# Output projection of the first attention in three products of rounded parts, for tiles 2 to 7

### What is the reference?

```python
x = x + attn0(layernorm(x))            # tokens 4 x 256, D = 256
#   inside attn0 (16 heads, 128 columns each, chunks of 64 tokens):
#   out = out.transpose(0, 1, 3, 2, 4).reshape(B, L, nh * d)     # 1024 tokens x 2048
#   out = out * silu(hs @ og_w.T)
#   return out @ o_w.T + o_b                                      # 2048 -> 256
x = x + context_attn0(layernorm(x))    # similarity with a context, softmax
x = x + ffn0(layernorm(x))
x = x + attn1(layernorm(x))
x = x + context_attn1(layernorm(x))
x = x + moe1(layernorm(x))
```

### Which lines change?

For tiles 2 to 7, `outT` and `o_w` are each split in a float32r rounded part and a float32r remainder, and each head's product becomes three: rounded x rounded, rounded x remainder, remainder x rounded. Tiles 0 and 1 stay as they were.

- The parts of `o_w`: ScalarE copies the rounded part in four pieces of four heads; VectorE subtracts for the remainder in four pieces of 128x1024, placed between its work for the last head.
- The parts of `outT`: for each of the 12 half tiles ScalarE copies 128x1024 into one of three buffers; VectorE subtracts for the first halves, GpSimd for the second halves, in place over `outT`.
- VectorE's turn of the context latent (`lat`) stands behind the addition of tiles 0 and 1 now, and `ln_rows` is cut in its two parts with a subtraction between them.
- The new buffers lie over memory that the loads of `wkc`, `a_w` and `e_sdn` fill, so these three are issued only after tile 7; the order of the other loads is kept.

The diff without the hunks on memory, on the new semaphores and the one where only a count of loads changes:

```diff
@@ -651,20 +671,20 @@
             for dst, src in ((f_w1[:], "f_w1"), (f_b1[:], "f_b1"), (f_w2[:], "f_w2"), (f_sel[:], "f_sel"), (f_v, "f_v"), (f_u, "f_u")):
                 sp.dma_start(dst, a[src]).then_inc(ld_3, 16)
             sp.dma_start(f_b2[:, :], a["f_b2"].partition_broadcast(P)).then_inc(ld_3, 16)
-            for dst, src in ((a_w, "a_w"), (a_b, "a_b"), (a_par, "a_par"), (a_ow, "a_ow"), (e_gate, "e_gate")):
+            for dst, src in ((a_b, "a_b"), (a_par, "a_par"), (a_ow, "a_ow"), (e_gate, "e_gate")):
                 sp.dma_start(dst[:], a[src]).then_inc(ld_4, 16)
             for dst, src in ((aob_row, "aob"), (e_rev, "e_rev")):
                 sp.dma_start(dst[:, :], a[src].partition_broadcast(P)).then_inc(ld_4, 16)
 
-            sp.dma_start(e_sdn[:], a["e_sdn"]).then_inc(ld_s, 16)
-            sp.wait_ge(outT_ok, 2 * H0)
-            sp.dma_start(wkc, a["wkc"]).then_inc(ld_a, 16)
             sp.wait_ge(o_mm, NT)
             for dst, src in ((qr_T, "qr_T"), (kr_T, "kr_T")):
                 sp.dma_start(dst, a[src]).then_inc(ld_g, 16)
-            sp.dma_start(wq, a["wq"]).then_inc(ld_a, 16)
+            for dst, src in ((wkc, "wkc"), (wq, "wq")):
+                sp.dma_start(dst, a[src]).then_inc(ld_a, 16)
+            sp.dma_start(a_w[:], a["a_w"]).then_inc(ld_aw, 16)
             for dst, src in ((kc_kv, "kc_kv"), (wo_T, "wo_T")):
                 sp.dma_start(dst, a[src]).then_inc(ld_p, 16)
+            sp.dma_start(e_sdn[:], a["e_sdn"]).then_inc(ld_s, 16)
             sp.wait_ge(wp_ok, HP2)
             sp.dma_start(rope, a["rope"]).then_inc(ld_t, 16)
             sp.wait_ge(al_ok, KT * 6)
...
@@ -735,12 +755,25 @@
                 pool.wait_ge(xs_ve, b + 1)
                 nc.gpsimd.tensor_tensor(x_v[:, 1, :], x_v[:, 0, :], half[:, 0:TB], ALU.pow).then_inc(xs_pw, 1)
 
+            def out_rest_last(t):
+
+                i, at = 2 * (t - 2) + 1, slice(t * P, t * P + P)
+                pool.wait_ge(out_rounded, i + 1)
+                nc.gpsimd.tensor_tensor(out_lo[:, H0 // 2:H0, at], outT[:, H0 // 2:H0, at], out_hi[:, i % 3].bitcast(F32),
+                                        ALU.subtract).then_inc(out_rest[1], 1)
+
+            out_rest_last(2)
             ln_power(1, 0)
+            out_rest_last(3)
+            out_rest_last(4)
             ln_power(1, 1)
             similarity_power(0)
+            out_rest_last(5)
             ln_power(2, 0)
             similarity_power(1)
+            out_rest_last(6)
             ln_power(1, 2)
+            out_rest_last(7)
             ln_power(2, 1)
             similarity_power(2)
             ln_power(1, 3)
...
@@ -1055,11 +1088,23 @@
                     head_rows(2 * i + j, j, 2, i)
             scale_of(H0 - 1, 1, 1)
             weigh_keys(H0 - 1, 1)
+            v.wait_ge(gate_mm, 2 * H0)
+            for n in range(4):
+                v.wait_ge(ow_rounded, n + 1)
+                of_heads = slice(4 * n, 4 * n + 4)
+                nc.vector.tensor_tensor(ow_lo_first[:, of_heads, :] if n < 3 else ow_lo_last[:, :, :], o_w[:, of_heads, :],
+                                        ow_hi[:, of_heads, :].bitcast(F32), ALU.subtract).then_inc(ow_rest, 1)
             for n in range(2):
                 mask_scores(H0 - 1, 1, n)
             for n in range(2):
                 gate_out(H0 - 1, 1, n)
 
+            def out_rest_first(t):
+
+                i, at = 2 * (t - 2), slice(t * P, t * P + P)
+                v.wait_ge(out_rounded, i + 1)
+                nc.vector.tensor_tensor(out_lo[:, 0:H0 // 2, at], outT[:, 0:H0 // 2, at], out_hi[:, i % 3].bitcast(F32),
+                                        ALU.subtract).then_inc(out_rest[0], 1)
 
             v.wait_ge(ld_k, 16 * 3)
             hf = XC // 2
...
@@ -1067,12 +1112,6 @@
             sin_b, cos_b = [w.unsqueeze(1) for w in (sin_k, cos_k)]
             nc.vector.tensor_tensor(rot_b[:, :, :, 0:hf], ctx_b[:, :, :, hf:XC], sin_b[:, :, :, 0:hf].broadcast_to([P, B, TB, hf]), ALU.mult)
             nc.vector.tensor_tensor(rot_b[:, :, :, hf:XC], ctx_b[:, :, :, 0:hf], sin_b[:, :, :, hf:XC].broadcast_to([P, B, TB, hf]), ALU.mult)
-            link(nc.vector.tensor_tensor(lat_b, ctx_b, cos_b.broadcast_to([P, B, TB, XC]), ALU.mult))
-            link(nc.vector.tensor_tensor(lat[:, :, :], lat[:, :, :], rot_k, ALU.add))
-            for j in range(2):
-                ins = nc.vector.tensor_copy(lat2[:, :, j * XC:j * XC + XC], lat[:, :, :])
-            ins.then_inc(lat_ok, 1)
-
             def similarity(b):
 
                 n = b % 2
...
@@ -1159,23 +1198,40 @@
                 add_out(TB * b + 1)
                 v.wait_ge(o_read, TB * b + TB)
 
+            out_rest_first(2)
             v.wait_ge(x_bias, 1)
             add_both(0)
-            ln_rows(1, 0)
-            add_both(1)
-            ln_rows(1, 1)
+            link(nc.vector.tensor_tensor(lat_b, ctx_b, cos_b.broadcast_to([P, B, TB, XC]), ALU.mult))
+            link(nc.vector.tensor_tensor(lat[:, :, :], lat[:, :, :], rot_k, ALU.add))
+            for j in range(2):
+                ins = nc.vector.tensor_copy(lat2[:, :, j * XC:j * XC + XC], lat[:, :, :])
+            ins.then_inc(lat_ok, 1)
+            ln_stats(1, 0)
+            out_rest_first(3)
+            ln_apply(1, 0)
+            add_out(2)
+            out_rest_first(4)
+            add_out(3)
+            v.wait_ge(o_read, 4)
+            ln_stats(1, 1)
+            out_rest_first(5)
+            ln_apply(1, 1)
             v.wait_ge(ld_2, 32)
             similarity(0)
             add_out(4)
             attend_context(0)
-            ln_rows(2, 0)
+            ln_stats(2, 0)
+            out_rest_first(6)
+            ln_apply(2, 0)
             similarity(1)
             add_out(5)
             v.wait_ge(o_read, 6)
-            ln_rows(1, 2)
+            ln_stats(1, 2)
+            out_rest_first(7)
+            ln_apply(1, 2)
             attend_context(1)
             ln_rows(2, 1)
-            v.wait_ge(ld_4, 16 * 7)
+            v.wait_ge(ld_4, 16 * 6)
             nc.vector.tensor_scalar(a_bs[:, 0:2], a_b[:, 0:2], D1 ** -0.5, None, ALU.mult)
             nc.vector.tensor_scalar(a_bs[:, 2:4], a_b[:, 2:4], a_par[:, 0:1], None, ALU.mult)
             nc.vector.tensor_scalar(a_bs[:, 4:6], a_b[:, 2:4], a_par[:, 1:2], None, ALU.mult).then_inc(a_bias, 1)
...
@@ -1578,8 +1634,22 @@
                     head_columns(2 * i + j, j, 2, True)
             head_columns(H0 - 2, 0, 2, True)
             head_columns(H0 - 1, 1, 2, False)
+            act.wait_ge(ld_o, 16)
+            for n in range(4):
+                nc.scalar.copy(ow_hi[:, 4 * n:4 * n + 4, :], o_w[:, 4 * n:4 * n + 4, :]).then_inc(ow_rounded, 1)
             for n in (2, 3):
                 columns(H0 - 1, n)
+
+            def out_round(i):
+
+                t, part = 2 + i // 2, i % 2
+                if i >= 3:
+                    act.wait_ge(o_half if part else o_mm, t - 2 if part else t - 1)
+                nc.scalar.copy(out_hi[:, i % 3], outT[:, H0 // 2 * part:H0 // 2 * part + H0 // 2, t * P:t * P + P]).then_inc(out_rounded, 1)
+
+            act.wait_ge(outT_ok, 2 * H0)
+            for i in range(3):
+                out_round(i)
 
             def latent_turned(n):
 
...
@@ -1644,13 +1714,22 @@
                     keep_fused(i)
 
             turned = bank[7]
+            out_round(3)
             ln_columns(1, 0, turned)
+            out_round(4)
             context_out(0)
+            out_round(5)
+            out_round(6)
             ln_columns(1, 1, turned)
+            out_round(7)
             context_exp(0)
             context_out(1)
+            out_round(8)
+            out_round(9)
             ln_columns(2, 0, turned)
+            out_round(10)
             context_exp(1)
+            out_round(11)
             hidden(0)
             ranks(0, 0)
             ln_columns(1, 2, turned)
...
@@ -2070,9 +2149,16 @@
 
             def out_tile(t, part):
 
-                if t >= 2 and part == 0:
+                if part == 0:
                     pe.wait_ge(o_read, t - 1)
-                out_heads(t, H0 // 2 * part, H0 // 2 * part + H0 // 2)
+                pe.wait_ge(ow_rest, 4)
+                pe.wait_ge(out_rest[part], t - 1)
+                i, at = 2 * (t - 2) + part, slice(t * P, t * P + P)
+                for h in range(H0 // 2 * part, H0 // 2 * part + H0 // 2):
+                    rounded = out_hi[:, i % 3, h % (H0 // 2), :]
+                    for m, (out_part, w_part) in enumerate(((rounded, ow_hi[:, h, :]), (rounded, ow_lo(h)), (out_lo[:, h, at], ow_hi[:, h, :]))):
+                        ins = mm(bank[t % 2][:, 0:D], out_part, w_part, start=(h == 0 and m == 0), stop=(h == H0 - 1 and m == 2))
+                ins.then_inc(o_mm if part else o_half, 1)
 
             def ffn_hidden(b):
 
...
@@ -2303,7 +2389,8 @@
             fuse_next(18, 19)
             ffn_out(3)
             fuse_next(20, 27)
-            pe.wait_ge(ld_4, 16 * 7)
```

(10 more changed lines are left out.)

### What did one profiled run look like?

How to read it: one execution, slowest core, us unless ns; L and a number is a source line. 1 busy time by engine, 2 the same in 40 slices (tenths; PEclk the granted TensorE clock), 3 DMA queues, 4 the chain that set the end, 5 groups by cost and what they waited for, 6 DMA issues and landing times.

```text
span 883.2 us, 18807 instructions
## 1 busy us (share of the span) xinstructions
PE 849.5 (96%) x6660; PEld 711.5 (81%) x6660; DVE 593.6 (67%) x1627; ACT 477.8 (54%) x1568; POOL 357.0 (40%) x304
## 2 busy tenths in 40 slices
PE   4999999999999999999999999999999999999997
PEld 4889999999998788887676666677777768899997
DVE  6577677777774385643656777776667754488887
ACT  3665665666652012434987782666667564533332
POOL 2234343443331010103656595767786664620000
PEclk9999999999999999999999999999999999999999
DMA  5111111110134101610000000000200010000000
GB/s 140 34 34 65 35 35 63 33 65 33 58 121 154 72 1 52 259 36 1 1 2 1 1 2 1 1 1 1 96 1 28 21 49 1 1 2 13 13 12 12
DMA packets 12378, 34.20 MB, mean 39 GB/s; under 512 B 2810, under 2 KB 7866, under 8 KB 11298
## 3 DMA queue, kind: packets, MB, share of 16 engines
q1 hardware_dynamic: 12322, 33.47, 11.1%
HBM read 32.41 MB, written 1.05 MB: 38 GB/s over the span
## 4 chain that ended last, share of the span: by engine, by line
PE 80%; DVE 9%; ACT 4%; POOL 3%; issue 3%; DMA 1%; SPq 0%; DVEq 0%; POOLq 0%
PE bank L1950 15%; PE bank L2379 6%; PE bank L2492 6%; PE bank L2066 6%; PE bank L1962 5%; PE bank L2418 4%; PE bank L2450 3%; PE bank L2442 3%; PE bank L2573 3%; PE bank L2431 3%; PE bank L1973 3%; PE bank L2196 2%; PE bank L2003 2%; PE bank L1988 2%; PE bank L2338 2%
## 5 line engine op out<-in xcount | busy, mean ns | idle before, releaser
L714 POOL TENSOR_TENSOR norm<-norm,half 128x8 f32<-128x8 f32 x32 | 52.5, 1642 | 133.9 <-DVE norm L939 133.9
L1950 PE MATMUL bank<-W_hi,H_hi 128*128 128x384 f32 x256 | 94.6, 369 | 1.6 <-DVE H_lo L923 0.7
L810 POOL TENSOR_TENSOR work<-work,l_rc 128x512 f32<-128x512 f32 x64 | 65.2, 1041 | 61.8 <-DVE l_rc L1303 61.8
L1950 PE MATMUL bank<-W_lo,H_hi 128*128 128x384 f32 x256 | 86.9, 339 | 0.0
L1950 PE MATMUL bank<-W_hi,H_lo 128*128 128x384 f32 x256 | 86.6, 338 | 0.0
L1785 ACT ACTIVATE work<-bank,l_nm 128x256 f32<-128x256 f32 x128 | 58.9, 473 | 41.6 <-DVE l_nm L1297 41.1
L766 POOL TENSOR_TENSOR work<-work,a_rc 128x512 f32<-128x512 f32 x64 | 65.3, 1042 | 39.5 <-DVE a_rc L1233 39.3
L1527 ACT ACTIVATE sq_out<-work 128x128 f32<-128x128 f32 x128 | 38.6, 302 | 55.4 <-DVE work L988 53.2
L1297 DVE TENSOR_REDUCE l_nm<-bank 128x2 f32<-128x512 f32 x64 | 41.2, 686 | 38.3 <-PE bank L2431 38.3
L1229 DVE TENSOR_REDUCE a_nm<-bank 128x2 f32<-128x512 f32 x64 | 43.0, 674 | 33.4 <-PE bank L2325 33.1
L691 POOL TENSOR_TENSOR ln_r<-ln_var,half 128x2 f32<-128x2 f32 x24 | 16.8, 698 | 117.1 <-DVE ln_var L890 116.8
(11 more groups left out here) (277 smaller groups left out, 2554.9 us busy)
## 6 DMA issues: line engine op xcount, KB each, us to landing
HN<-in_w_head SPq DMA_DIRECT2D x14, 512.0 KB, 3.3
work<-in_qkv_b SPq DMA_DIRECT2D x16, 192.0 KB, 3.4
o_w<-in_o_w SPq DMA_DIRECT2D x1, 2048.0 KB, 10.1
big<-in_wq SPq DMA_DIRECT2D x1, 2048.0 KB, 11.7
o_w<-in_wo_T SPq DMA_DIRECT2D x1, 2048.0 KB, 16.9
big<-in_e_gu SPq DMA_DIRECT2D x1, 2048.0 KB, 7.7
work<-in_wkc SPq DMA_DIRECT2D x1, 1536.0 KB, 6.4
big<-in_qr_T SPq DMA_DIRECT2D x1, 1536.0 KB, 6.4
```

The lines of the kernel that those rows point to most:

```text
L714: nc.gpsimd.tensor_tensor(norm[:, 1, a, :], norm[:, 0, a, :], half[:, 0:NT], ALU.pow).then_inc(ss_pow, 1)
L810: nc.gpsimd.tensor_tensor(l_p[:, n], l_p[:, n], l_rc[:, n, :].unsqueeze(2).broadcast_to([P, TB, S]), ALU.mult).then_inc(lp_ok, 1)
L1950: ins = mm(PJ[t % 3][:, 0:3 * D0], x_part[:, k, cols], w_part[:, j, k, 0:3 * D0], start=(k == 0 and m == 0), stop=(k == KT - 1 and m == 2))
```

### How fast was the old version?

| | |
|---|---|
| time, median of 3 | 884.57 us (883.17 to 885.33) |
| time of the profiled execution | 884.98 us |
| span of the profile | 883.2 us |
| TensorE busy | 849.5 us (96%) |
| weight loads of TensorE busy | 711.5 us (81%) |
| VectorE busy | 593.6 us (67%) |
| ScalarE busy | 477.8 us (54%) |
| GpSimd busy | 357.0 us (40%) |
| TensorE's granted clock | 1.00 of full speed |
| projection products (line 2066), busy | 58.8 us, 256 instructions, from 272.7 to 348.5 us |

### Did it help?

The kernel now needs 0.98% more time.

The changed kernel took 892.38 us (median of 4 runs, 892.28 to 895.22), beside 884.29 us for the kernel before. The ratio is 1.0098, with a 95% interval of 1.0086 to 1.011: it is slower by about 8 us, where 878.4 us was forecast. The profiled execution after the change is the longest of the four; the other three took 892.3 to 892.4 us, at a granted clock of 0.996 where it had 0.994.

A forecast was written before the change was run, and what follows sets the result against it. The prediction took TensorE to bound the kernel, with VectorE as the narrow place. It summed 884.6 - 7.7 (cheaper products) + 1.5 (waits at transposes) = 878.4 us, with a range of 875.9 to 882.4 us.

The forecast's parts named there:

- Three float32r products: TensorE, tiles 2 to 7: three float32r products take 0.352 us per head, 0.080 us less than now, saving 7.7 us.
- VectorE's four subtractions for the weights: VectorE before tile 2: the four were expected to fit while it waits for the last head's scores.
- ScalarE and GpSimd have room: ScalarE's copies and GpSimd's six subtractions, about 2.40 us each, were taken to fit; VectorE was called the narrow place.
- Waits of 1.5 us in all at two transposes: TensorE between half tiles: waits of 0.5 to 1 us at two transposes, adding 1.5 us in all.
- Before the change VectorE has no wait for TensorE from 312.8 to 335.3 us: VectorE, 312.81 to 335.34 us: no wait for TensorE; two added subtractions fall in it, partly in gaps left by GpSimd's power.
- The late loads land in time: Loads issued later should still land before the weights are fused, waiting behind those needed first; no cost was added.
- The way to a slower end: VectorE's order sets TensorE's pace; all ten subtractions, 12.2 us, become waits: 889.1 us. Slower by over 0.3% had chance 0.06.

### Why was the prediction wrong?

The main cause: GpSimd's six subtractions of 128x1024 elements held up VectorE, which feeds TensorE in this stretch. While one of them ran (2.37 us), an operation of VectorE with two inputs in SBUF did not get on, even one on 2 columns (2.36 us for 0.16 us). Five of these on the chain held VectorE up for 9.9 us. With GpSimd's subtractions cut to 2 columns, and the rest of that remainder left out, the kernel took 881.1 us instead of 892.4 us; with them moved to VectorE, nothing left out, it took 883.8 us. (The kernel before took 884.3 us beside the changed kernel and 885.0 us beside the runs with parts cut or moved.)

The steps of the prediction, one by one:

- Three float32r products cost 0.352 us per head instead of 0.432 us, 7.7 us over tiles 2 to 7. Right, and a little large: a half tile fell from 3.46 to 2.87 us (12 x 0.59 = 7.1 us). With the remainders of `outT` cut to 2 columns on both engines the kernel took 876.4 us, 8.6 us under the kernel before.
- VectorE's four subtractions for the weights fit into its wait for the last head. Right: they ended at 281.7 us, VectorE then waited 1.45 us for the scores, and tile 2 began 0.9 us earlier than before, of which 0.45 us was there already at 272.4 us, ahead of the four.
- "ScalarE and GpSimd have room", so GpSimd's six subtractions cost nothing. This is the step that failed. GpSimd did have the time, busy 42% of the span. But its work was priced by its own time alone, and what it cost was VectorE's time, 9.9 us. The Trainium skill has the rule that decides here, in "SBUF — State Buffer", section "Who interferes with whom": a VectorE instruction with two SBUF inputs contends with a GpSimd instruction that reads SBUF, whoever issues first gets the shared pair of ports for the whole instruction, and an instruction with at most one SBUF input outside the two-port modes does not contend. The trace agrees: the five stretched operations have two SBUF inputs. The three on 2 columns end within 0.02 us of GpSimd's instruction, and the two large ones 0.55 and 0.67 us behind it. Two additions with one input from PSUM, beside GpSimd's subtraction at 291.3 us, kept their 0.75 us. With VectorE's six subtractions cut to 2 columns, a pair of normalizations with one full tensor input each was stretched too, 2.81 us for 0.73 us; no run shows in which mode they ran.
- Waits of 1.5 us in all at two transposes. Far too small: TensorE waited 11.1 us at four transposes, 6.1 us of it at one. Two things lengthened VectorE's path to them, and a third came on top. The first is the stop above. The second is that a subtraction in the gap of GpSimd's power was taken as partly free: it made the power itself longer, 1.60 us for 0.70 us, four times, 3.6 us on VectorE's chain. With VectorE's six subtractions for `outT` cut to 2 columns the powers were back at 0.70 us and the kernel took 888.6 us. The third, not a wait itself, is what TensorE's idleness did to its clock: after waits of 2.51 and 6.14 us the granted clock was 0.50, and 33 products ran 0.094 us slower each, 3.1 us.
- Before the change VectorE has no wait for TensorE from 312.8 to 335.3 us. Nearly right: it has one of 0.23 us, at 317.3 us. This stretch grew from 22.5 to 30.7 us, by three stops (6.3 us) and two longer powers (1.8 us); the two subtractions of VectorE in it lie inside the powers and cost nothing besides.
- The late loads land in time. Right: TensorE's wait for `kr_T` was 0.2 us.

The way to a slower end that the prediction gave, all ten subtractions of VectorE as waits and 889.1 us, had the right sign by another mechanism. The four for the weights cost nothing that shows, and the six others together with the powers brought 3.8 us when cut from the changed kernel, while GpSimd's six, which that sum does not hold, brought 11.3 us.

The sum as measured, for the spans of the profiled executions, 883.2 to 893.3 us (10.1 us, where the medians differ by 8.1 us): -0.9 us for the earlier start of tile 2, -7.1 us for the products, +12.4 us of waits between tile 2 and the end of tile 7 (11.1, 0.9 and 0.4 us), +3.1 us of slow products, +0.7 us behind the stretch. That makes 8.2 of 10.1 us. The other 1.9 us I can't assign; the transposes at half clock (1.09 us for 0.63 us at 341.84 us) are part of it.

### What carries over to other kernels?

Before elementwise work goes to an idle GpSimd, look at what VectorE runs at that time: each of its operations with two SBUF inputs that meets the GpSimd instruction can grow to that instruction's whole length, however small it is. Operations with one full tensor input are not all safe either: with VectorE's subtractions cut, two normalizations from SBUF to SBUF took 2.81 us in place of 0.73 us beside one of GpSimd's. If VectorE's chain feeds the bounding engine, such work belongs on VectorE itself (883.8 us for 892.4 us here), or where VectorE waits anyway: GpSimd's subtraction at 309.46 us fell into such a wait and stretched nothing. Work of VectorE with one input in PSUM was not held up (0.75 us as usual). The other way round, a long two-input operation of VectorE isn't a free filler for the time in which it waits for GpSimd, since GpSimd's small step waits for it.

### What did the runs show that I had not expected?

- The exchange is paid in both directions. GpSimd's 2-column power took 0.70 us alone and 1.60 us beside a VectorE subtraction of 1.22 us, with GpSimd's own subtractions there or not; VectorE's 2-column operation took 0.16 us alone and 2.29 to 2.36 us beside a GpSimd subtraction of 2.33 to 2.39 us.
- A stopped operation shows in the trace as busy, not as waiting. VectorE's busy time rose by 614.8 - 593.6 = 21.2 us, while the work that was put on it is ten subtractions of 1.22 us, 12.2 us; the 9.9 us of stretching account for the rest, to within 1 us. So no list of waits names GpSimd's subtractions as the cause; the length of a small operation beside its usual length does.
- TensorE's granted clock was 0.50 behind an idle stretch of 2.51 us (0.50 from 302.9 to 306.1 us). With GpSimd's subtractions cut, the longest wait was 1.8 us and the clock stayed at 1.00. With all of them on VectorE, products behind a wait of 3.0 us again started 0.213 us apart.
